# Mixture-of-experts head: where one expert's split, the mixer's parameters and the gate values are made

## The chip, the cores and the metric

The kernel runs on one core of a Trainium2 chip. The metric is the device time of one execution in microseconds; three runs of the kernel before took 1318.91 to 1320.59 us, median 1319.13. A profiled execution gives the trace from which all rows come.

## The reference

The block works on 2048 tokens of width 512 in float32, in three parts that each add to the residual x:

```
x = x + 0.5 * ffn(layernorm(x))      # first stage
x = x + mixer(layernorm(x))          # state-space mixer
x = x + 0.5 * ffn(layernorm(x))      # second stage

ffn(x):                              # 8 experts, 2 per token
    logits = x @ gate_w.T            # [2048, 8]
    top_w, top_i = top_k(logits, 2)
    top_w = softmax(top_w)
    out = sum over the 2 chosen e of top_w * (x @ expert_w[e] + expert_b[e])

mixer(x):                            # 32 heads of 64, 8 groups, 32 states
    z, xBC, dt = split((x @ W_in + b_in) * mup)
    xBC = silu(causal conv of 4 taps(xBC) + conv_b)
    dt = softplus(dt + dt_bias);  a = exp(-dt * exp(A_log))
    y = scan over tokens with decay a, + D * x;  y = y * silu(z)
    return group_rms_norm(y) * norm_w @ W_out + b_out
```

Both stages use the same expert weights.

## The kernel before

It is written per engine, each with its own order of instructions and semaphores; nothing is scheduled by a planner. Tokens are 16 tiles of 128, in 4 blocks (NQ = 4) of 4 tiles (QT = 4).

Float32 products are made as three float32r products of a high and a low part. For the eight experts' weights the high part is a conversion on ScalarE (`w_hi`, line 555: into `m.w[HI]`, counted by `w_hi_made` in quarters, KD = 4 to an expert), the low part a subtraction on VectorE (`w_low`, line 594: 128x2048 for one expert, `w_raw - high`). SyncE loads the raw weights (line 420), and once all eight low parts are made (`w_lo_made`) it stores both parts to memory for the second stage (line 429).

The first stage's head. VectorE makes the statistics of all four blocks (line 388), GpSimd the reciprocal roots. ScalarE normalises tile after tile; TensorE turns each tile (`head_turn`, line 1616), ScalarE copies it out of its bank (line 1686), and after each block TensorE makes the gate products and turns them (`head_gate`, `head_logits`, in the order of the list `HEAD_ORDER`, line 1597). Between tiles ScalarE makes the high parts of experts 0 to 2 in quarters, and behind the head those of 3 to 7 (line 581). VectorE takes the logits of a block (`choose`, line 660: sum, two largest, one-hot), and behind blocks 0, 1 and 2 makes the low part of experts 0, 1 and 2.

Routing (`route`, line 678), all on VectorE with short products on TensorE: counts and ranks (lines 499 to 501), the slot of each choice, one-hot tables (lines 708 to 717) that TensorE multiplies (line 509) into a table of tokens by slot. The table (line 729) releases GpSimd's gathers, the places (line 732) its scatters. Then come the gate values (lines 733 to 737): from the exponential that ScalarE made (line 587) the two weights of each token, used only where expert outputs are combined. In the first stage VectorE then makes the mixer's parameter columns (`parameters`, line 861: 17 small instructions that read bank 4, where TensorE's `parameters`, line 903, has turned the parameter rows, behind the rank products), and then the low parts of experts 3 to 7.

The input rows of these parameters lie in `m.eb`, where the expert biases (2 MB, one copy to each partition) are loaded once TensorE has turned them (`params_T`, line 457). VectorE widens one of them first (`widen_d`, line 855).

The expert loop has 39 slot tiles. GpSimd gathers a tile's 128 token rows (line 615), TensorE turns them (line 519), ScalarE makes the high part (line 592), VectorE the low part (line 748), TensorE does 12 products (line 530), VectorE adds the bias (line 757), GpSimd scatters the rows (line 609). Gathers run up to three tiles ahead. In the first stage TensorE turns tile 0 as soon as it is there, and enters the loop when `params_made` is set and `w_lo_made` is 8 (line 542). Behind the loop SyncE reads the rows back and VectorE combines them block by block (`combine`, line 774). The second stage takes the split weights from memory, and has its own head (`last_vector`, line 1723), which calls the same `choose`, `route` and `expert_vector`.

Of the kernel before, what the change touches and what calls it, by code (L numbers as in the profile page):

```python
# [26 lines left out]
ALU = mybir.AluOpType  # L27
# [4 lines left out]
D = 512  # L32
KD = D // P
# [79 lines left out]
def build(nc, hidden, w_in, b_in, conv_w, conv_b, a_log, d_param, dt_bias, norm_w, w_out, b_out,  # L113
          mup, gate_w, expert_w, expert_b, out):
    ctx = ExitStack()
    with ctx:
# [365 lines left out]

        def mix_tensor(pe, m, after_ranks=None):

            pe.wait_ge(masks_made, 1)
            for what, n in HEAD_ORDER:
# [4 lines left out]
                else:  # L491
                    head_logits(pe, m, n)
            expert_tensor(pe, m, after_ranks)

        def expert_tensor(pe, m, after_ranks=None):
            pe.wait_ge(m.sent_ready, m.at(1, 1))
# [4 lines left out]
            nc.tensor.matmul(banks[3][:, 0:P], ones16[:], cum, start=False, stop=True).then_inc(m.ranks_done, 1)  # L501
            if after_ranks:
                after_ranks()

            for n in range(2 * NT):
# [47 lines left out]
        def mix_scalar(act, m):  # L553
# [26 lines left out]
            act.wait_ge(nm.turned, HEAD_STEPS)  # L580
            for e in range(3, NE):
                w_hi(e)
# [43 lines left out]
        def mix_vector(dve, st, m, block_ready, after_norm, after_table):  # L626
# [19 lines left out]
            def low_part(e):  # L646
                dve.wait_ge(m.w_hi_made, m.at(KD * NE, KD * (e + 1)))
                w_low(nc.vector, m, e).then_inc(m.w_lo_made, 1)

            for q in range(NQ):  # L650
                choose(dve, st, m, q * QT, (q + 1) * QT, head_banks[q])
                if q < NQ - 1:
                    low_part(q)
            route(dve, st, m)
            after_table()
            for e in range(NQ - 1, NE):
                low_part(e)
# [20 lines left out]
        def route(dve, st, m):  # L678
# [53 lines left out]
            nc.vector.tensor_tensor(m.place[:], m.taken[:, 1, :], m.taken[:, 2, :], ALU.add).then_inc(m.table_ready, 1)  # L732
            dve.wait_ge(m.gate_exp, m.at(1, 1))
            st.then(nc.vector.tensor_scalar(m.gate_e[:, 2, :], m.gate_e[:, 1, :], 1.0, None, ALU.add))
            st.then(nc.vector.reciprocal(m.gate_e[:, 0, :], m.gate_e[:, 2, :]))
            st.did(nc.vector.tensor_scalar(m.gates[:, 0, :], m.gate_e[:, 0, :], 0.5, None, ALU.mult))
            st.did(nc.vector.scalar_tensor_tensor(m.gates[:, 1, :], m.gate_e[:, 0, :], 0.5, m.gate_e[:, 1, :], ALU.mult, ALU.mult))

        def expert_vector(dve, st, m):
# [28 lines left out]
            for u in range(U):  # L768
                if u < U - 1:
                    low(n, u + 1)  # L770
                result(n, u)


        def combine(dve, st, m, q):
# [1435 lines left out]
```

## Time and profile before

| | us |
|---|---|
| median of three runs | 1319.13 |
| lowest, highest | 1318.91, 1320.59 |
| the profiled execution | 1318.82 |
| its span in the trace | 1316.8 |
| VectorE busy in the span | 984.3 |
| TensorE busy in the span | 1116.3 |

Times in the trace are counted from the start of the span. The first stage's combination begins at 229.30, and the second stage turns its first slot tile at 1143.70; between them lies the mixer and the second stage's head. A row of the views in order of time gives start, duration, engine, line, operation, what it writes and reads, and in brackets how long the engine had been idle and what released it. VectorE instructions overlap by some 0.1 us, so durations are read from start to start where it matters.

### The profile page before, as it was taken

How to read it: one execution, taken by the hardware profiler on the slowest of the kernel's cores; microseconds unless marked ns; L12 is line 12 of the kernel's file. 1: busy time of each engine (PE TensorE's matmuls, PEld its weight loads, DVE VectorE, ACT ScalarE, POOL GpSimd, SP SyncE). 2: the span in 40 equal slices, each digit the busy share in tenths (PEclk: the TensorE clock that was granted, in tenths of full speed). 3: DMA queues.
4: the chain of work that ended last, by engine and by line, in shares of the span. 5: the costliest groups of instructions: out<-in, count | busy, mean ns of one | idle time of the engine just before them, and what ended most of it. 6: DMA issues, size and time to landing. Idle time of an engine off the chain costs nothing.

```text
span 1316.8 us, 26372 instructions
## 1 busy us (share of the span) xinstructions
PE 1116.3 (85%) x7747; PEld 886.2 (67%) x7748; DVE 984.3 (75%) x1596; ACT 568.4 (43%) x1285; POOL 304.1 (23%) x280
## 2 busy tenths in 40 slices
PE   4368995395879999999999999999999997499980
PEld 2246784384657778778777777787777784378860
DVE  5843332977678999998999999989989997534436
ACT  5511110458645454555546464645455455111110
POOL 1034553120001111111111111121111122266640
PEclk9779998697889999999999999999999998699995
DMA  9679545566683434333442423243334325885439
GB/s 357 230 299 413 168 163 165 204 115 159 206 213 91 113 95 117 106 92 95 120 106 74 125 88 114 84 117 106 99 96 120 82 82 198 311 332 165 159 122 380
DMA packets 113935, 213.33 MB, mean 162 GB/s; under 512 B 13759, under 2 KB 41003, under 8 KB 109511
## 3 DMA queue, kind: packets, MB, share of 16 engines
q1 hardware_dynamic: 96688, 150.59, 36.8%
q0 software_dynamic: 16896, 61.88, 14.4%
q14 instruction: 52, 0.42, 0.1%
q8 instruction: 21, 0.34, 0.1%
q10 hardware_dynamic: 278, 0.10, 0.0%
HBM read 149.60 MB, written 62.91 MB: 161 GB/s over the span
## 4 chain that ended last, share of the span: by engine, by line
PE 53%; DVE 27%; issue 10%; ACT 5%; DMA 3%; DVEq 1%; POOL 1%; SPq 0%; ACTq 0%; POOLq 0%
PE bank L530 16%; PE bank L1172 10%; PE bank L1078 10%; DVE x_c L1376 7%; PE bank L1041 3%; DVE xres L779 3%; PE bank L1105 3%; DVE wts L1398 3%; PE bank L519 2%; DVE x_c L1459 2%; DVE xres L1450 2%; PE bank L1090 2%; PE bank L1135 1%; DVE w_lo L1358 1%; DMA pair_rows<-mix_y_sb,mix_place 1%
## 5 line engine op out<-in xcount | busy, mean ns | idle before, releaser
L1078 PE MATMUL bank<-xn_hi,w_hi 128*128 128x512 f32 x512 | 207.8, 406 | 4.7 <-DVE w_lo L1358 4.7
L1078 PE MATMUL bank<-xn_lo,w_hi 128*128 128x512 f32 x512 | 201.1, 393 | 0.0
L1078 PE MATMUL bank<-xn_hi,w_lo 128*128 128x512 f32 x512 | 201.1, 393 | 0.0
L757 DVE TENSOR_TENSOR mix_y_sb<-bank,mix_eb 128x512 f32<-128x512 f32 x78 | 54.0, 692 | 171.8 <-issue 95.5
L1172 PE MATMUL bank<-wo_hi,y_both 128*128 128x512 f32 x512 | 169.0, 401 | 2.5 <-DVE y_both L1372 1.4
L1398 DVE TENSOR_TENSOR_SCAN wts<-a_flat,ident 128x512 f32<-128x512 f32 x128 | 163.2, 1276 | 4.0 <-DMA a_flat<-a_rows 4.0
L592 ACT CAST mix_xg_T_hi<-bank 128x512 fp32r<-128x512 f32 x78 | 45.8, 587 | 256.7 <-PE bank L519 256.7
L1376 DVE SCALAR_TENSOR_TENSOR x_c<-x_raw,par,x_c 128x512 f32<-128x512 f32 x192 | 143.2, 760 | 10.7 <-DVE x_c L1376 0.9
L1514 POOL TENSOR_TENSOR rs_grp<-v_grp,minus_half 128x4 f32<-128x4 f32 x32 | 58.6, 1831 | 358.8 <-DVE v_grp L1427 358.8
L1508 POOL TENSOR_TENSOR c_ring<-c_ring,e_ring 128x512 f32<-128x512 f32 x32 | 56.8, 1775 | 340.4 <-DMA e_ring<-e_rows 181.7
L1078 PEld LDWEIGHTS bank<-xn_hi,w_hi 128*128 128x128 f32 x512 | 97.0, 189 | 30.1 <-DVE w_lo L1358 5.1
L1172 PEld LDWEIGHTS bank<-wo_hi,y_both 128*128 128x128 f32 x512 | 97.9, 191 | 23.6 <-DVE y_both L1372 1.8
L615 POOL DMA_INDIRECT mix_xg<-xn_rows,mix_table x78 | 78.3, 1004 | 143.1 <-PE bank L519 73.3
L1300 ACT ACTIVATE x_tok<-bank,dt_tok 128x64 f32<-128x64 f32 x512 | 108.7, 366 | 5.6 <-issue 2.1
L1078 PEld LDWEIGHTS bank<-xn_hi,w_lo 128*128 128x128 f32 x512 | 97.0, 189 | 20.7
L1078 PEld LDWEIGHTS bank<-xn_lo,w_hi 128*128 128x128 f32 x512 | 97.1, 190 | 18.6
L530 PE MATMUL bank<-mix_w_all,mix_xg_T_hi 128*128 x312 | 102.6, 411 | 2.8 <-DVE mix_y_sb L757 1.9
L1172 PE MATMUL bank<-wo_lo,y_both 128*128 128x512 f32 x256 | 101.1, 395 | 0.0
L609 POOL DMA_INDIRECT pair_rows<-mix_y_sb,mix_place x78 | 77.1, 989 | 59.7 <-DVE mix_y_sb L757 52.4
L1450 DVE SCALAR_TENSOR_TENSOR xres<-bank,rs_grp,xres 128x512 f32<-128x512 f32 x128 | 89.5, 739 | 0.8 <-PE bank L1172 0.5
L1421 DVE TENSOR_TENSOR wts<-wts,g_in 128x1024 f32<-128x1024 f32 x64 | 78.2, 1223 | 5.3 <-DVE b_dec L1410 0.2
L530 PE MATMUL bank<-mix_w_hi,mix_xg_T_hi 128*128 x156 | 66.1, 423 | 8.4 <-issue 8.3
(265 smaller groups left out, 2119.7 us busy)
## 6 DMA issues: line engine op xcount, KB each, us to landing
a_flat<-a_rows SPq DMA_DIRECT2D x128, 256.0 KB, 3.7
w_raw<-in_L_attn_W_in_dram SPq DMA_DIRECT2D x36, 256.0 KB, 3.9
mix_w_raw<-in_L_ffn_expert_w_dram SPq DMA_DIRECT2D x8, 1024.0 KB, 11.7
xn_rows<-mix_xn SPq DMA_DIRECT2D x8, 1024.0 KB, 7.6
w_parts_hi<-mix_w_hi SPq DMA_DIRECT2D x8, 1024.0 KB, 20.6
w_parts_lo<-mix_w_lo SPq DMA_DIRECT2D x8, 1024.0 KB, 22.9
mix_w_raw<-pair_rows SPq DMA_DIRECT2D x8, 1024.0 KB, 10.3
g_rows<-g_stage SPq DMA_DIRECT2D x16, 512.0 KB, 3.2
```

The lines of the kernel that those rows point to most:

```text
L530: last = nc.tensor.matmul(out_banks[u][:], m.xg_T[px][:, u, k, :], m.weights(pw, e, k), start=(k == 0 and n == 0), stop=(k == KD - 1 and n ...
L609: nc.gpsimd.indirect_dma_start(pair_rows[:, :], bass.IndirectOffsetOnAxis(m.place[:, n:n + 1], 0), m.y_sb[:, n % U, :], None).then_inc(m.y ...
L615: nc.gpsimd.indirect_dma_start(m.xg[:, n % U, :], None, xn_rows[:, :], bass.IndirectOffsetOnAxis(m.table[:, n:n + 1], 0)).then_inc(m.xg_in ...
L1078: last = nc.tensor.matmul(banks[i % 2][:], w_grp[pw][:, i, k, :], xn[px][:, k, b.tb * BLK:(b.tb + 1) * BLK], start=(k == 0 and n == 0), st ...
L1172: last = nc.tensor.matmul(out_bank(b, i)[:], y_part[py][:, j, i * P:(i + 1) * P], wo[pw][:, j, :], start=(j == 0 and n == 0), stop=(j == C ...
L1300: last = nc.scalar.activation(x_tok[:, c, h * HD:(h + 1) * HD], half_banks[c // 2][:, first:first + HD], ACT.Copy, scale=dt_tok[:, ds(b.gr ...
L1376: ins = nc.vector.scalar_tensor_tensor(dst, src[:, k:k + BLK], w[k], dst, ALU.mult, ALU.add)
L1398: nc.vector.tensor_tensor_scan(wts[:, c, :], a_rep[:, c, :], ident4[:], 0.0, ALU.mult, ALU.add).then_inc(scan_done, 1)
L1421: nc.vector.tensor_tensor(w, w, g, ALU.mult).then_inc(wts_ready, 1)
L1450: nc.vector.scalar_tensor_tensor(row, out_bank(b, i)[:], rs_grp[:, b.par, i:i + 1], row, ALU.mult, ALU.add).then_inc(out_added, 1)
L1508: nc.gpsimd.tensor_tensor(c_ring[:, b.par, :], c_ring[:, b.par, :], e_ring[:, b.par, :], ALU.mult).then_inc(cdec_made, 1)
L1514: nc.gpsimd.tensor_tensor(rs_grp[:, b.par, :], v_grp[:], minus_half[:, 0:QT], ALU.pow).then_inc(rs_ready, 1)
```

## The change

- TensorE turns the mixer's parameter rows behind the logits of block 0 in place of behind the rank products.
- VectorE makes the parameter columns behind block 1's choices and expert 1's low part.
- Expert 3's high part is made by VectorE as a copy, behind expert 2's low part and ahead of block 3's choices, and its low part right behind it. ScalarE makes the high parts of 4 to 7 behind the head, and the counts that the low parts wait for are adapted.
- VectorE makes the low parts of 4 to 7 behind routing.
- The four instructions of the gate values leave `route` and stand behind the expert loop, in both stages. At the end of `route` VectorE waits for the place table instead.

```diff
--- before.py
+++ after.py
@@ -480,7 +480,7 @@
                 sp.dma_start(out_rows[:, a:e, :], xres[:, a:e, :]).then_inc(all_stored, 16)
             sp.wait_ge(all_stored, 16 * len(ends))
 
-        def mix_tensor(pe, m, after_ranks=None):
+        def mix_tensor(pe, m, after_ranks):
 
             pe.wait_ge(masks_made, 1)
             for what, n in HEAD_ORDER:
@@ -490,18 +490,17 @@
                     head_gate(pe, m, n)
                 else:
                     head_logits(pe, m, n)
-            expert_tensor(pe, m, after_ranks)
-
-        def expert_tensor(pe, m, after_ranks=None):
+                    if n == 0:
+                        after_ranks()
+            expert_tensor(pe, m)
+
+        def expert_tensor(pe, m):
             pe.wait_ge(m.sent_ready, m.at(1, 1))
             sent = m.sent[:, :, :].rearrange("p e t -> p (e t)")
             cum = m.cum[:, :, :].rearrange("p e t -> p (e t)")
             nc.tensor.matmul(banks[3][:, P:P + NE], ones16[:], m.cum[:, :, NT - 1], start=True, stop=True)
             nc.tensor.matmul(banks[3][:, 0:P], earlier16[:], sent, start=True, stop=False)
             nc.tensor.matmul(banks[3][:, 0:P], ones16[:], cum, start=False, stop=True).then_inc(m.ranks_done, 1)
-            if after_ranks:
-                after_ranks()
-
             for n in range(2 * NT):
                 pe.wait_ge(m.low_ready, m.at(2 * NT // HOT, n // HOT + 1))
                 pe.wait_ge(m.high_ready, m.at(2, n // NT + 1))
@@ -578,7 +577,7 @@
                 elif what == "gate":
                     head_part(act, m, n)
             act.wait_ge(nm.turned, HEAD_STEPS)
-            for e in range(3, NE):
+            for e in range(NQ, NE):
                 w_hi(e)
             expert_scalar(act, m)
 
@@ -644,16 +643,22 @@
             after_norm()
 
             def low_part(e):
-                dve.wait_ge(m.w_hi_made, m.at(KD * NE, KD * (e + 1)))
+                dve.wait_ge(m.w_hi_made, KD * (e + 1 if e < NQ - 1 else e))
                 w_low(nc.vector, m, e).then_inc(m.w_lo_made, 1)
 
             for q in range(NQ):
                 choose(dve, st, m, q * QT, (q + 1) * QT, head_banks[q])
                 if q < NQ - 1:
                     low_part(q)
+                if q == NQ - 3:
+                    after_table()
+                if q == NQ - 2:
+                    dve.wait_ge(m.w_in[NQ - 1], m.w_before + 16)
+                    where = slice((NQ - 1) * KD * D, NQ * KD * D)
+                    st.then(nc.vector.tensor_copy(m.w[HI][:, where], m.w_raw[:, where]))
+                    w_low(nc.vector, m, NQ - 1).then_inc(m.w_lo_made, 1)
             route(dve, st, m)
-            after_table()
-            for e in range(NQ - 1, NE):
+            for e in range(NQ, NE):
                 low_part(e)
             expert_vector(dve, st, m)
 
@@ -730,11 +735,7 @@
             st.did(nc.vector.scalar_tensor_tensor(m.taken[:, 2, :], m.taken[:, 0, :], 0.0, spare_row[:], ALU.is_equal, ALU.mult))
             st.then(nc.vector.scalar_tensor_tensor(m.taken[:, 1, :], m.taken[:, 0, :], float(TOKENS), m.taken[:, 1, :], ALU.add, ALU.add))
             nc.vector.tensor_tensor(m.place[:], m.taken[:, 1, :], m.taken[:, 2, :], ALU.add).then_inc(m.table_ready, 1)
-            dve.wait_ge(m.gate_exp, m.at(1, 1))
-            st.then(nc.vector.tensor_scalar(m.gate_e[:, 2, :], m.gate_e[:, 1, :], 1.0, None, ALU.add))
-            st.then(nc.vector.reciprocal(m.gate_e[:, 0, :], m.gate_e[:, 2, :]))
-            st.did(nc.vector.tensor_scalar(m.gates[:, 0, :], m.gate_e[:, 0, :], 0.5, None, ALU.mult))
-            st.did(nc.vector.scalar_tensor_tensor(m.gates[:, 1, :], m.gate_e[:, 0, :], 0.5, m.gate_e[:, 1, :], ALU.mult, ALU.mult))
+            dve.wait_ge(m.table_ready, m.at(2, 2))
 
         def expert_vector(dve, st, m):
             dve.sem_inc(m.y_ready, U)
@@ -769,7 +770,16 @@
                 if u < U - 1:
                     low(n, u + 1)
                 result(n, u)
-
+            gate_values(dve, st, m)
+
+
+        def gate_values(dve, st, m):
+            dve.wait_ge(m.gate_exp, m.at(1, 1))
+            st.then(nc.vector.tensor_scalar(m.gate_e[:, 2, :], m.gate_e[:, 1, :], 1.0, None, ALU.add))
+            st.then(nc.vector.reciprocal(m.gate_e[:, 0, :], m.gate_e[:, 2, :]))
+            st.did(nc.vector.tensor_scalar(m.gates[:, 0, :], m.gate_e[:, 0, :], 0.5, None, ALU.mult))
+            st.did(nc.vector.scalar_tensor_tensor(m.gates[:, 1, :], m.gate_e[:, 0, :], 0.5, m.gate_e[:, 1, :], ALU.mult, ALU.mult))
+            st.wait()
 
         def combine(dve, st, m, q):
```

## Rows read from the trace of the kernel before

**Rows 1.** The page: its first line, and the shares of its chain of waits by engine.

```profile
span 1316.8 us, 26372 instructions
...
PE 53%; DVE 27%; issue 10%; ACT 5%; DMA 3%; DVEq 1%; POOL 1%; SPq 0%; ACTq 0%; POOLq 0%
```

**Rows 2.** Busy time by stretch: us, PE, PEld, DVE, ACT, POOL busy (instructions), PEclk, DMA share, GB/s.

```profile
61.70:75.50 13.80, 1.11 (x4) 0.71 (x4) 13.48 (x28) 0.59 (x1) 6.46 (x4) 0.50 0.27 77
```

**Rows 3.** VectorE in order of time: start us, us, engine line operation.

```profile
38.18 2.29 DVE L597 TENSOR_TENSOR mix_w_lo<-mix_w_raw,mix_w_hi 128x2048 fp32r<-128x2048 f32 x1 [0.55 <-ACT mix_w_hi L559]
...
41.40 0.29 DVE L664 TENSOR_REDUCE mix_logits<-bank 128x32 f32<-128x128 f32 x1 [0.92 <-PE bank L1647]
...
43.46 2.29 DVE L597 TENSOR_TENSOR mix_w_lo<-mix_w_raw,mix_w_hi 128x2048 fp32r<-128x2048 f32 x1
...
45.66 0.28 DVE L664 TENSOR_REDUCE mix_logits<-bank 128x32 f32<-128x128 f32 x1
...
48.77 0.17 DVE L686 TENSOR_SCALAR mix_total_i<-bank 128x8 int32<-128x8 f32 x1 [0.44 <-PE bank L501]
```

**Rows 4.** All engines in order of time, from placing the slots to the loop.

```profile
61.61 0.20 DVE L732 TENSOR_TENSOR mix_place<-mix_taken 128x39 uint32<-128x39 f32 x1
...
62.38 0.17 DVE L868 COPY par<-bank 128x16 f32<-128x16 f32 x1
...
64.40 11.10 DVE L597 TENSOR_TENSOR mix_w_lo<-mix_w_raw,mix_w_hi 128x2048 fp32r<-128x2048 f32 x5 [0.15 <-DVE parb L892]
...
75.99 1.11 PE L519 MATMUL bank<-ident,mix_xg 128*128 128x128 f32 x4 [8.75 <-DVE mix_w_lo L597]
```

**Rows 5.** The chain of waits at the loop's start: start us, us, what.

```profile
77.89 5.04 PE bank L530 x12
...
83.36 2.78 PE bank L530 x12
...
1147.41 4.52 PE bank L530 x12
```

**Rows 6.** VectorE by line and form: count, busy us, mean ns, idle before and releaser.

```profile
L597 DVE TENSOR_TENSOR mix_w_lo<-mix_w_raw,mix_w_hi 128x2048 fp32r<-128x2048 f32 x8 | 18.0, 2288 | 0.9 <-ACT mix_w_hi L559 0.8 <-DVE parb L892 0.2
...
L2010 DVE TENSOR_SCALAR e_ring<-e_ring 128x512 f32<-128x512 f32 x1 | 0.4, 427 | 6.8 <-ACT e_ring L1914 6.8
...
L629 DVE CAST iota<-iota_p 128x128 f16<-128x128 f32 x1 | 0.2, 221 | 0.0
```

**Rows 7.** In order of time: TensorE and ScalarE in the head, ScalarE's last high part.

```profile
28.26 1.06 PE L1626 MATMUL bank<-ident,mix_xn 128*128 128x128 f32 x4
...
30.73 0.59 ACT L1686 COPY mix_xt<-bank 128x512 f32<-128x512 f32 x1
...
52.59 1.90 ACT L559 CAST mix_w_hi<-mix_w_raw 128x2048 fp32r<-128x2048 f32 x1 [0.59 <-DMA mix_w_raw<-in_L_ffn_expert_w_dram]
```

**Rows 8.** GpSimd's and TensorE's first slot tiles, in order of time.

```profile
62.34 1.21 POOL L615 DMA_INDIRECT mix_xg<-xn_rows,mix_table  x1 [39.75 <-DVE mix_place L732]
...
65.12 2.39 POOL L615 DMA_INDIRECT mix_xg<-xn_rows,mix_table  x1 [0.30 <-issue]
...
66.12 1.11 PE L519 MATMUL bank<-ident,mix_xg 128*128 128x128 f32 x4 [5.55 <-DMA mix_xg<-xn_rows,mix_table]
...
67.82 1.89 POOL L615 DMA_INDIRECT mix_xg<-xn_rows,mix_table  x1 [0.30 <-issue]
```

**Rows 9.** What SyncE's queue waited for, up to 80 us: total, times, longest.

```profile
SPq L458 <- PE bank L911: 8.5, 1, 8.5
```

**Rows 10.** In order of time: second stage's first tile, and both combinations.

```profile
1143.70 1.11 PE L519 MATMUL bank<-ident,mix_xg 128*128 128x128 f32 x4 [5.10 <-DMA mix_xg<-xn_rows,mix_table]
...
1145.54 0.69 DVE L748 TENSOR_TENSOR mix_xg_T_lo<-bank,mix_xg_T_hi 128x512 fp32r<-128x512 f32 x1 [5.02 <-ACT mix_xg_T_hi L592]
...
229.30 1.41 DVE L779 SCALAR_TENSOR_TENSOR xres<-mix_w_raw,gates,xres 128x512 f32<-128x512 f32 x2 [11.73 <-DMA mix_w_raw<-pair_rows]
...
1289.98 2.74 DVE L779 SCALAR_TENSOR_TENSOR xres<-mix_y_pick,gates,xres 128x512 f32<-128x512 f32 x4 [11.11 <-DMA mix_y_pick<-pair_rows]
```

## The prediction

> **What bounds the kernel now.** I read the page's totals and its chain first [rows 1]: TensorE carries about half of the chain, VectorE a quarter, and the profiled execution has a span of 1316.8 us. The change touches the first routing stage and moves four tiny instructions of each stage, so everything else is left to those places. The table by stretches comes next [rows 2]: in 61.70 to 75.50, from the finished slot table to the first expert, VectorE is busy 13.48 of 13.80 us, TensorE 1.11, ScalarE 0.59. That stretch is VectorE's alone.
>
> Then VectorE in order of time. After the low part of expert 1 starts at 38.18 it meets the logits of block 2 at 41.40, does the choices of block 2 and the low part of expert 2 (start 43.46), and goes straight into the choices of block 3 at 45.66 [rows 3]. From there to 75.4 it waits only 0.44 us, for the rank products. The slots are placed at 61.61, gate values follow, the mixer's parameters start at 62.38, five low parts at 64.40, and behind the last of them TensorE, idle for 8.75 us "by DVE mix_w_lo", turns the second slot tile at 75.99 [rows 4]; its first expert starts at 77.89 [rows 5]. The first tile had been turned at 66.12 already. So the loop starts when VectorE has done all of its work, and the change is worth what it takes out of VectorE's line between 38.18 and 75.4. Other engines count only if they become later than that line.
>
> **The change, part by part (VectorE's line).** Start to start, a low part takes 45.66 - 43.46 = 2.20 us.
>
> 1. Parameters. They take 64.40 - 62.38 = 2.02 us with their waits [rows 4], 17 instructions. They are moved behind expert 1's low part, which ends its turn at 38.18 + 2.20 = 40.38. VectorE was idle from there to 41.40, some 1.02 us. New start of block 2's choices: 40.38 + 2.02 = 42.40, so 1.00 us late, and 1.02 us of the old idle is used. Its logits (41.40) and ScalarE's high part of expert 2 are there by then.
>
> 2. Block 2's choices and expert 2's low part as before, 45.66 - 41.40 = 4.26: to 46.66.
>
> 3. Expert 3, split on VectorE. The low part, 2.20 us, is only moved. The high part is new here: ScalarE made it, off the path; now VectorE copies 128x2048 f32 into fp32r. The trace before has no such copy. Bounds: a two-input f32 operation of that size takes 2.29 us; a one-input f32 operation of 128x512 took 427 ns and a cast of 128x128 221 ns [rows 6], hence (427 - 221)/384 = 0.536 ns per element and 427 + 1536 x 0.536 = 1250 ns. I take 1.25, since those rows are one-input operations with SBUF on both sides as the copy is, and one of them converts. With 0.04 us for the wait between the two: 46.66 + 1.25 + 0.04 = 47.95, and block 3's choices start at 47.95 + 2.20 = 50.15, that is 4.49 us later than at 45.66. Its weights are no wait: ScalarE went through experts 3 to 6 right behind its own head work and waited for a load only at expert 7, at 52.59 [rows 7].
>
> 4. From block 3's choices to the place table the work is the same: 61.61 + 4.49 = 66.10. The rank products run 4.5 us later after a longer rest of TensorE; VectorE's 0.44 us wait for them could at most double, bound 0 to +0.4, I take 0, since the wait holds the semaphores as well as the products.
>
> 5. Gate values go. Behind the place operation only its own completion is waited for: 0.20 + 0.04 to 66.34. Before, parameters started at 62.38, that is 0.77 after 61.61; now 0.24, so 0.53 us is saved.
>
> 6. Four low parts instead of five: 66.34 + 4 x 2.20 = 75.14, against 64.40 + 5 x 2.20 = 75.40.
>
> The sum: -0.53 (gates) - 1.02 (idle used) + 1.29 (copy) = -0.26 us. With the copy at 2.29 it is +0.78.
>
> **What else moves.** TensorE makes the five parameter transposes behind block 0's logits instead of behind the rank products, which is ahead of the turn at 28.26. They take some 1 us (five transposes; the turn's four take 1.06). ScalarE is the busy engine there, and fetches that turn's bank only at 30.73 [rows 7], so the turn may end up to 30.7 where it ended 29.32: 1.4 us of room for 1 us. If it leaked through, block 1's logits would be late, and they stand in front of an idle stretch of VectorE. Price 0, at most +0.5 since block 1's logits are waited for and their delay could be passed on. The parameters' input row, widened by VectorE at about 21 us, is there long before. SP waited 8.5 us for these transposes before it requested the expert biases (2 MB) [rows 9]. Now it doesn't wait, and the request follows the load of expert 7 by 8.5 us less. The latter could be slowed by at most that: ScalarE, which started expert 7's high part at 52.59 and needs 1.90 us [rows 7], would end by 63.0; VectorE needs it at 66.34 + 3 x 2.20 = 72.9. Hidden with 10 us to spare; the biases are wanted only at 75. ScalarE loses one high part (1.9 us) that nobody waited for.
>
> The slot table is ready 4.49 us later, so the gathers start later, and now all of them beside low parts; before, the parameters stood there. The gather at 62.34 and the next ran beside short operations; the gather at 65.12 took 2.39 us with low parts running and ended 67.51, the one at 67.82 took 1.89 and ended 69.71 [rows 8]. Low parts began at 64.40, 66.60, 68.80: each gather ended 0.9 us behind the next beginning. I lay this pattern onto the new line, where low parts begin at 66.34, 68.54, 70.74, 72.94 and end at 75.14. Gather 1 starts at 62.34 + 4.49 = 66.83 and ends 69.4; gather 2 from 69.7 to 71.6; gather 3 from 71.9 to 73.8; gather 4 from 74.1 to 76.0. The first tile was on TensorE 66.12 - 63.55 = 2.57 us after its gather ended, so tile 1 is turned at about 72.0 and tile 2 has landed at about 74.2, against 75.7 when it is wanted. Slack 1.5 us, price 0; if it's used up, at most +1.
>
> The Trainium skill has a rule on exactly this, in "SBUF — State Buffer", section "Who interferes with whom": a VectorE instruction with two SBUF inputs contends with a GpSimd instruction that reads SBUF, and the one that comes second blocks for the whole instruction. The ends at 0.9 us behind a beginning agree with that. By the pattern of the rows the sum stays -0.26; by the rule at its harshest it is rival B's +4.7.
>
> The second stage and the ends of both. In the second stage the gate values stood in front of the first gathers: VectorE then waited 5.02 us, until 1145.54, for the first turned tile [rows 10]. Removing them there only lengthens that wait. Behind each expert loop, the four are added ahead of the combination, which waits 11.73 us and 11.11 us for rows to be read back [rows 10]: some 0.8 us (62.38 - 61.61) in 11 us of cover. Both terms 0. Nothing is queued behind them on VectorE that another engine waits for.
>
> TensorE's clock: it was granted 0.50 of full speed in the stretch before the loop [rows 2], the lower of the levels 1.2 and 2.4 GHz, and the first expert took 5.04 us against 2.78 for the second; in the second stage the first took 4.52, with its first turn 3.7 us ahead of it and not 11.8 [rows 5, 10]. Now the first turn comes at 72 and not at 66, nearer to the loop. So the first expert may cost between 4.5 and 5.04: a gain of 0 to 0.5. I take 0, and 2.26 as the far end.
>
> **Sum.** The loop starts 0.26 us earlier and everything behind it moves along. Profiled execution: 1318.82 us, of which 1316.8 span and 2.0 around it, so about 1318.6. The median of the runs before is 0.31 above that execution, 1319.13: 1319.13 - 0.26 = 1318.9 us. What this kernel can tell from no change is 0.2%, 2.6 us; the forecast is "within 0.2%".
>
> **Rivals.**
> A. The account above, with its small unknowns (copy up to +1.04, rank wait +0.4, logits +0.5, gather 2 up to +1, clock down to -0.5): between -1.3 and +1.7. Chance 0.82.
> B. Locked gathers, the slower side. Low parts follow each other without a gap, and GpSimd never gets in before the last one ends at 75.14. For: two of four gathers took about double. Against: both got in at the very next beginning. It decides when the first gather's end is later than about 72.5. Price: gather from 75.14, first turn 3.78 us later as 66.12 stood behind 62.34 (78.92), first expert 1147.41 - 1143.70 = 3.71 us after that turn: 82.63 against 77.89, +4.7 us: 1323.9. Chance 0.06.
> C. The clock rises before the first expert, since turning and loop stand closer: the first expert takes 2.78, -2.26; with -0.26 it makes -2.5: 1316.6. For: 4.52 in the second stage. Against: 4.52 is still slow. A little more from the second slot tile would pass 0.2%. Chance 0.08.
> D. The change doesn't do what it says: the freed time is not VectorE's alone, as biases or expert 7 land late and one of them replaces VectorE at 75. Loss would be what passes 75.1; from 10 us of slack that needs landing after 71. Chance 0.04, at 1320 to 1324.
>
> Faster by over 0.2%: 0.06 (most of C's tail). Slower: 0.08 (B and half of D). Same: 0.86. Range for 8 in 10: case A about 1318.9 with -1.3 and +1.7 and the spread of single runs (1318.91 to 1320.59): 1317.0 to 1320.9.
>
> **What would show it.** Parameters at 40.4 and no idle before block 2's logits; a VectorE copy of 128x2048 of 1.2 us at 46.7; block 3's choices at 50.1; four low parts from 66.3 to 75.1; gathers of about 2.4, 1.9, 1.9, 1.9 us; first expert at 77.6; unchanged waits of about 11 us before both combinations, reduced by 0.8. The forecast is wrong if the copy takes over 2.3 us, if TensorE waits at 75 for a DMA and not for a low part, or if the span moves while the first expert starts at 77.6: then the cause lies where I have put zero.

## The result: 0.43% slower, and none of it where the change works

| | before | after |
|---|---|---|
| median, five runs of each, side by side | 1319.9 us | 1325.55 us |
| lowest to highest | 1318.91 to 1322.83 | 1324.77 to 1326.68 |
| profiled execution, its span | 1318.82, 1316.8 | 1324.77, 1323.0 |

The ratio is 1.0043, with an interval of 1.0029 to 1.0058: 5.7 us slower (3.8 to 7.6). The forecast was no change, 1318.9 us.

**Profile after: the head came out as worked out.** VectorE of the changed kernel in order of time (start us, us, engine line operation, last in brackets the idle time before it and what ended it); these lines answer to [rows 3, 4]:

```profile
37.80 2.29 DVE L596 TENSOR_TENSOR mix_w_lo<-mix_w_raw,mix_w_hi 128x2048 fp32r<-128x2048 f32 x1 [0.55 <-ACT mix_w_hi L558]
40.01 0.17 DVE L878 COPY par<-bank 128x16 f32<-128x16 f32 x1
...
42.02 0.29 DVE L669 TENSOR_REDUCE mix_logits<-bank 128x32 f32<-128x128 f32 x1
...
46.28 1.22 DVE L658 CAST mix_w_hi<-mix_w_raw 128x2048 fp32r<-128x2048 f32 x1
...
65.68 0.20 DVE L737 TENSOR_TENSOR mix_place<-mix_taken 128x39 uint32<-128x39 f32 x1
65.91 8.89 DVE L596 TENSOR_TENSOR mix_w_lo<-mix_w_raw,mix_w_hi 128x2048 fp32r<-128x2048 f32 x4
```

The parameters fill the idle time ahead of block 2's logits (which no longer has a bracket), the copy takes 1.22 us, and the four low parts follow the place table at once. TensorE and GpSimd at the loop's start, answering to [rows 4, 5, 8]; first both from their views in order of time:

```profile
66.41 2.87 POOL L614 DMA_INDIRECT mix_xg<-xn_rows,mix_table  x1 [44.30 <-DVE mix_place L737]
...
73.74 1.89 POOL L614 DMA_INDIRECT mix_xg<-xn_rows,mix_table  x1 [0.30 <-issue]
```

```profile
75.26 1.11 PE L518 MATMUL bank<-ident,mix_xg 128*128 128x128 f32 x4 [2.45 <-DVE mix_w_lo L596]
```

then the chain of waits of the same stretch (start us, us, what):

```profile
77.24 5.18 PE bank L529 x12
...
82.86 2.78 PE bank L529 x12
```

The first expert starts at 77.24, where it started at 77.89 [rows 5]. Yet the span is 6.2 us longer. I followed both traces from landmark to landmark:

| start of | before | after | difference |
|---|---|---|---|
| first expert, first stage | 77.89 | 77.24 | -0.65 |
| first combination | 229.30 | 229.57 | +0.27 |
| the mixer's first residual add | 406.01 | 405.35 | -0.66 |
| the mixer's last block of adds | 1103.32 | 1106.35 | +3.03 |
| first expert, second stage | 1147.41 | 1150.46 | +3.05 |
| combination, second stage | 1289.98 | 1296.37 | +6.39 |
| the span's end | 1316.8 | 1323.0 | +6.2 |

The mixer, which the diff doesn't touch, became 3.7 us longer (701.0 against 697.3). The second stage's loop became 3.3 us longer in this pair of traces. That second figure can't be put down to the change: between these two landmarks before has 142.6 us and the changed kernel 145.9, but the other traces of this study have anything from 142.4 to 146.5, among them 146.4 in a kernel with the head of before and 143.7 in one with the changed order of work.

**The wait that is new.** The mixer is a loop over its eight weight groups; the first block and the last three stand outside, and one turn is four blocks. The waits of VectorE in the changed kernel, 410 to 1110 us (for what, us in total, times, longest):

```profile
DVE xres L1460 <- issue: 13.6, 6, 2.6
DVE state L1450 <- PE bank L1145: 11.7, 8, 1.6
...
DVE x_c L1469 <- PE bank L1145: 3.0, 2, 1.6
...
DVE w_lo L1368 <- issue: 1.6, 7, 0.2
```

The same view of the kernel before has no such wait of `w_lo`, and for the residual adds only the last two of these:

```profile
DVE x_c L1459 <- PE bank L1135: 13.2, 9, 1.7
DVE state L1440 <- PE bank L1135: 12.4, 8, 1.6
...
DVE xres L1450 <- PE bank L1172: 0.5, 1, 0.5
DVE xres L1450 <- POOL rs_grp L1514: 0.2, 1, 0.2
```

"issue" means that the engine waited for nothing that the profile shows. It is there six times, once at each turn back of the loop, ahead of the first VectorE instruction of the turn:

```profile
588.76 1.40 DVE L1460 SCALAR_TENSOR_TENSOR xres<-bank,rs_grp,xres 128x512 f32<-128x512 f32 x2
592.31 0.75 DVE L1460 SCALAR_TENSOR_TENSOR xres<-bank,rs_grp,xres 128x512 f32<-128x512 f32 x1 [2.15 <-issue]
```

All issue waits together come to 15.2 us, but the waits for TensorE's banks ahead of `x_c` fall from 13.2 to 3.0. Most of the new waiting thus takes the place of old waiting, and the mixer lost 3.7 us and not 15.2.

One more line of the page differs, among the DMA queues (queue, kind: packets, MB, share). Before, then after:

```profile
q14 instruction: 52, 0.42, 0.1%
```

```profile
q14 instruction: 82, 0.67, 0.2%
```

Thirty more packets of 8 KB; between 300 and 1100 us there are 73 against 42, five more a turn. So I suspected that VectorE's instructions arrive late: the change has the same 282 VectorE instructions in the mixer's loop, but the loop starts three instructions later in VectorE's code (537 against 534, counted in the built programs). By VectorE's instructions in the two traces the three are expert 3's copy, new on VectorE, and two more semaphore waits; the gate values and the parameters stood ahead of the mixer before as well, at other places. The Trainium skill has the mechanism, in "Runtime: NRT & Kernel Launch", section "Instruction fetch mechanics": an engine's instruction memory is a queue of two blocks of 16 KiB, and "A taken branch whose target isn't in the current 2-page window forces a DMA fetch of the target page before execution can continue". A loop of 282 instructions lies in two blocks of 256 or in three, by where it starts. The packets and the place of the waits in this trace agree with that.

The trace also has VectorE's sequencer, the part that hands out its instructions. From the branch at the turn back to the sequencer's next instruction it takes 0.25 to 0.31 us in the kernel before and 3.9 to 4.4 us in the changed one; the engine still has handed-out work for some 1.9 us of that, and the rest is the issue wait. Inside a turn of the changed kernel the sequencer stops some 0.35 us longer than before at three places, rows 28, 156 and 282 of the 282: the second is ahead of `w_lo`, the third is the branch itself.

### The profile page after: what moved, and what is told of

It reads as the page before. It is cut to its first block, busy times and chain, and to the rows that moved or that the text cites. A ratio compares the mean times of both kernels' runs of the same rounds, so it can differ in the third digit from the quotient of the medians.

```text
span 1323.0 us, 26374 instructions
## 1 busy us (share of the span) xinstructions
PE 1118.7 (85%) x7747; PEld 885.8 (67%) x7748; DVE 985.4 (74%) x1597; ACT 567.1 (43%) x1284; POOL 305.1 (23%) x280
## 4 chain that ended last, share of the span: by engine, by line
PE 52%; DVE 27%; issue 10%; ACT 4%; DMA 4%; DVEq 1%; POOL 1%; SPq 0%; ACTq 0%; POOLq 0%
PE bank L529 16%; PE bank L1182 10%; PE bank L1088 9%; DVE x_c L1386 7%; PE bank L1051 3%; DVE xres L789 3%; PE bank L1115 3%; DVE wts L1408 3%; PE bank L518 3%; DVE x_c L1469 2%; DVE xres L1460 2%; PE bank L1100 2%; PE bank L1145 2%; DVE w_lo L1368 1%; DMA pair_rows<-mix_y_sb,mix_place 1%
## 5 line engine op out<-in xcount | busy, mean ns | idle before, releaser
L1408 DVE TENSOR_TENSOR_SCAN wts<-a_flat,ident 128x512 f32<-128x512 f32 x128 | 156.4, 1223 | 3.6 <-DMA a_flat<-a_rows 3.6
## 6 DMA issues: line engine op xcount, KB each, us to landing
w_parts_lo<-mix_w_lo SPq DMA_DIRECT2D x8, 1024.0 KB, 22.2
```

What stands on the lines that cost most here:

```text
L1408: nc.vector.tensor_tensor_scan(wts[:, c, :], a_rep[:, c, :], ident4[:], 0.0, ALU.mult, ALU.add).then_inc(scan_done, 1)
```

## The experiments

The intervals are of medians against the kernel before, run in turn with it; its own runs spread from 1315 to 1325 us, so a single execution decides nothing by its time, but does by its waits and packets. "First expert" is the landmark of the first stage.

**First: is it the place of the code?** The edit is N empty semaphore increments on VectorE, between the first expert loop and the first combination, where VectorE waits 11 us anyway:

```
             first_vector(dve)
+            for _ in range(N):
+                dve.sem_inc(waited, 1)
```

The kernel before with 3 (the changed kernel's place, with none of its edits) and with 30; the changed kernel with 30; and the changed kernel with 30 and expert 3's high part back on ScalarE:

```
-            for e in range(NQ, NE):
+            for e in range(3, NE):
                 w_hi(e)
...
-                    st.then(nc.vector.tensor_copy(m.w[HI][:, where], m.w_raw[:, where]))
-                    w_low(nc.vector, m, NQ - 1).then_inc(m.w_lo_made, 1)
+                    low_part(NQ - 1)
```

> The kernel before, with three semaphore increments that nobody waits for on VectorE between the first expert loop and the first combination, in a wait of 11 us. Theory A (code position): the changed kernel is slower because its mixer loop on VectorE stands three instructions later in the code and each of the six turns back to the loop's start then waits some 2.1 to 2.6 us for instructions. Then this kernel, which has nothing else of the change, shows the same six waits ahead of the first residual addition, about 73 instruction packets of 8 KB in the mixer where the kernel before has 42, and is 3 to 6 us slower than before. Theory B (the moved work costs it: gathers, parameters or gate values): no change, within 1 us, and no such waits.

> The kernel before with 30 such increments at the same place. Theory A, if the waits come only for start positions in a narrow band: no waits, time as before within 1 us; if it is slower by 3 to 6 us with the waits in the trace, the band is wide. Theory C (any added instruction costs): slower than the kernel with three by some ten times its loss. Theory B: as before.

> The changed kernel with 30 such increments at the same place. Theory A with a narrow band: the six waits are gone and the time is that of the forecast, 0 to 1 us below before. Theory B: as slow as the changed kernel, +5 to +6 us.

> The changed kernel with the 30 increments, and expert 3's high part made on ScalarE again as in the kernel before, its low part still ahead of block 3's choices. VectorE's line loses the copy of 1.25 us: the first expert starts 1.2 us earlier than in the changed kernel, at about 76.0. Theory A: 1.5 to 2.5 us faster than before. Theory B: slower than before.

| | ratio | q14 packets, 300 to 1100 us | issue waits a turn |
|---|---|---|---|
| before with 3 | 1.0043 (1.0028 to 1.0058) | 72 | 2.1 us |
| before with 30 | 0.9999 (0.9987 to 1.0011) | 43 | none |
| changed with 30 | 1.0006 (0.9993 to 1.0019) | 43 | none |
| changed with 30, high part on ScalarE | 0.9994 (0.9981 to 1.0007) | 43 | none |

Three empty instructions in the kernel before make the changed kernel's whole loss, and thirty in the changed kernel take it away. The waits view of before with 3 has the changed kernel's two lines:

```profile
DVE xres L1450 <- issue: 12.2, 6, 2.1
...
DVE w_lo L1358 <- issue: 1.6, 7, 0.2
```

The edits themselves can't be told from no change. With the high part on ScalarE the first expert comes at 76.36, 0.9 us before the changed kernel's and 1.2 before that of its neighbour with 30 (77.60): the copy is a cost at that landmark, though none that the total shows. I had expected 1.5 to 2.5 us less than before for that kernel; its 0.8 us less can't be told from nothing.

**Second: where the band lies, and whose packets these are.** 1, 16 and 26 increments on VectorE; and 60 on ScalarE (`act.sem_inc`), whose loop in the mixer has 309 instructions.

> The kernel before with one semaphore increment on VectorE ahead of the first combination, to find the edge of the band: with none there are no waits at the turn of the mixer loop, with three there are six. If the loop's 282 instructions lie just inside two blocks of instructions before, one step more may or may not cross; waits in the trace (six, of about 2 us, ahead of the first residual addition of a turn) and about 73 packets of 8 KB in the mixer say crossed, 42 and none say not. Both are possible; a middle state (fewer or shorter waits) would speak against a block edge.

> The kernel before with 16 increments. If the positions with waits form one band behind the edge (the Trainium skill, 'Runtime: NRT & Kernel Launch', section 'Instruction fetch mechanics', puts a block at 256 instructions and two blocks in reach; by those figures, an estimate, 282 instructions need a third block for some 25 start positions), then 16 lies in it: six waits, +5 to +6 us as with three. If the three increments hit a single unlucky position, or the loss comes from something that three instructions displaced, there are no waits and the time is as before.

> The kernel before with 26 increments, near the far edge. By the same estimate the band ends some 25 positions behind its beginning; with 30 there were no waits. Waits say that the band is at least 24 wide (from 3 to 26), none that it is narrower. Either way the first expert starts at 77.4 to 77.9 us.

> The kernel before with 60 increments on ScalarE and none on VectorE. ScalarE's mixer loop has 309 instructions. The 42 packets of 8 KB that the mixer of the kernel before takes are either ScalarE's, because its loop lies over three blocks, and then they fall to a few here, or they stay at about 42. Time: within 0.2% of before in either case, as ScalarE waits for TensorE 4 us at the turn of its loop; if the time falls by over 2 us, ScalarE's turn was on the path.

With 1 it is like before (42 packets, no issue wait of the mixer's loop, one execution of 1318.09 us). With 26 there are 72 packets and two waits a turn; its one execution took 1331.51 us:

```profile
DVE wts L1398 <- issue: 13.2, 6, 2.8
...
DVE xres L1450 <- issue: 6.7, 6, 1.6
```

The band of places with extra packets is thus 24 to 28 wide. By the 256-instruction blocks of the Trainium skill ("Runtime: NRT & Kernel Launch", section "Instruction fetch mechanics") an estimate of the width is 25, the starts from which a loop of 282 reaches into a third block: the runs agree with that estimate. It gives the width and not the place. Counted from the start of VectorE's code, instruction 534 is 22 instructions into a block of 256, and a third block would be reached from 231 on, so the blocks must be counted from elsewhere. The sequencer shows the place. With 3 increments its extra 0.35 us stands right ahead of the branch, the loop's last instruction; with 16 and with 26 that stop stands at rows 271 and 260, and the others that show stand at 15 for 28 and at 133 for 156: 13 and 23 rows earlier, within two, as the loop was moved on. So 3 is the first start at which the loop reaches over that edge, and the band, from 3 to at least 26 and at most 29, is 24 to 27 wide.

With 60 on ScalarE the packets fell to 13 and the time stood (0.9996, 0.9981 to 1.001). So 29 of the 42 packets of before were ScalarE's, and they cost nothing that the time shows.

With 16 my expectation of 5 to 6 us more was wrong in sign: 0.9968 (0.9952 to 0.9984), with 73 packets and a wait a turn:

```profile
DVE xres L1450 <- issue: 6.4, 6, 1.3
```

A wait of 1.1 us a turn and 4 us *less*: something else had moved.

**Third: the same at other places.** The changed kernel with 13 (the loop where before with 16 has it), before with 10 and with 20:

> The changed kernel with 13 empty increments on VectorE between the first expert loop and the first combination, so that its mixer loop starts where it starts in the kernel before with 16. Theory (the place of the block edge in the loop sets the time, whatever stands ahead of it): about 73 instruction packets between 300 and 1100 us, short issue waits of about 1.1 us once a turn, and the ratio of the kernel before with 16: 0.995 to 0.998. Rival (the gain with 16 was an accident of that one program, or the moved work has its own cost in the mixers): 1.000 to 1.004.

> The kernel before with 10 empty increments on VectorE at that place. Theory: inside the band, so about 73 packets and six waits or more; the time hangs on which instruction of the loop the wait meets. Between the waits of 2.1 us at 3 (ratio 1.0043) and 1.1 us at 16 (ratio 0.9968) I expect a wait of 1.1 to 2.1 us and a ratio between the two, near 1.000. A rival that counts only the waits' sum gives 1.005 to 1.010 for every place in the band.

> The kernel before with 20 empty increments on VectorE at that place. Theory: inside the band (73 packets, a wait a turn or two); if a short wait is what shifts the engines into the shorter third block, the ratio is below 1 as with 16; if two waits a turn have begun as with 26, it is 1.004 to 1.010. I take the former, 0.997, with no great trust.

| increments on before | issue waits a turn | ratio |
|---|---|---|
| 3 | 2.1 + 0.2 | 1.0043 (1.0028 to 1.0058) |
| 10 | 1.1 to 1.9 | 0.9983 (0.9969 to 0.9998) |
| 16 | 0.8 to 1.3 | 0.9968 (0.9952 to 0.9984) |
| 16, as the changed kernel with 13 | 0.7 to 1.0 | 0.9994 (0.998 to 1.0009) |
| 20 | 0.6 to 1.7 + 0.8 to 1.7 | 1.0045 (1.0032 to 1.0057) |
| 30 | none | 0.9999 (0.9987 to 1.0011) |

The gain of the place 16 did not come back in full in the changed kernel (0.9994 for 0.9968; the intervals overlap between 0.998 and 0.9984, and the two ran on different chips, each beside the kernel before). With 20 I had taken 0.997; the second wait decided otherwise. So neither "each wait costs" nor "this place is good" holds.

**Fourth: the delay without the fetch.** The kernel before with 30, and a reduction of a constant on VectorE that nothing else needs, ahead of the first residual add of each turn (seven times, as it also runs where the loop is entered): 2,000 elements, 920 elements, or 1,160 elements there and again ahead of the block's first state.

```
             if not b.first:
+                if not isinstance(b.g, int) and b.k == 1:
+                    dve.wait_ge(ident4_made, GH)
+                    nc.vector.tensor_reduce(spare[:], ident4[:, None, 0:500].to_broadcast([P, 4, 500]), AX_X, ALU.add)
                 add_out(dve, b.plus(-1), QT - 1)
```

> The kernel before with 30 empty increments (ratio 0.9999, no issue waits), and one tensor_reduce of 2,000 elements (about 2.1 us by the 1,024-element products' 1.22 us) ahead of VectorE's first residual add of each turn of the mixer loop, six in all. It is a delay of the length and at the place of the issue wait of 2.1 us, with no instruction packet. Theory A (the wait costs by its length alone): the packets stay near 43, the mixer is 3 to 4 us longer and the ratio is 1.002 to 1.005. Rival B (the fetch costs something beside the wait, or the moved code changes something else): ratio 0.998 to 1.001.

> The same with 920 elements, about 1.0 us, the length of the issue wait with 16 increments. Theory A (other engines cover a delay below some 1.9 us at this place): ratio 0.996 to 1.0005, below 1 if the delay itself puts the third block of a turn at 22.2 us instead of 23.3. Rival (each us of VectorE's delay is a us of the loop): ratio 1.004.

> The same with two delays of 1,160 elements (about 1.3 us each) a turn, one ahead of the first residual add and one ahead of the first state of the block, as the two issue waits with 20 increments stand. Theory A: the first block of a turn takes 23.2 to 23.6 us instead of 22.0, the mixer 7 to 10 us more, ratio 1.004 to 1.007 as with 20 increments (1.0045). Rival B: 0.998 to 1.002.

They came to 2.23, 1.10 and 1.35 + 1.33 us, with 43 packets and no issue wait at the turn. Ratios: 1.0015 (1.0003 to 1.0028), 1.0005 (0.9991 to 1.0018), 1.005 (1.0032 to 1.0068). So a delay of 1.1 us a turn is hidden, one of 2.2 costs 2 us in all, somewhat under what I expected, and two of 1.3 cost 6.6 us, as the two waits with 20 increments do (the first block took 22.8 us, not the 23.2 and more expected). The last of the three has an issue wait of its own; its waits view has one line,

```profile
DVE wts L1422 <- issue: 1.5, 7, 0.4
```

some 0.2 us once a turn. Its 43 packets are those of the kernel with 30 alone, so no fetch is shown for it. No gain appears in any of them. What the changed kernel has beyond the 2.2 us delay is the 0.2 us ahead of `w_lo`. Times from one `v_grp` (once a block) to the next, per turn:

| | 1st | 2nd | 3rd | 4th block | turn |
|---|---|---|---|---|---|
| before | 22.0 | 22.4 | 23.3 | 22.4 | 90.0 |
| delay of 2.2 us | 22.4 | 22.2 | 23.3 | 22.4 | 90.3 |
| changed | 22.5 to 23.0 | 22.2 | 23.6 | 22.4 | 90.7 to 91.2 |
| before with 16 | 22.0 or 22.5 | 22.3 | 22.2 or 23.3 | 22.5 | 89.1 to 90.4 |

The 0.3 us in the third block is the wait at `w_lo`. But the third block can also take 22.2 us, and there lay the gain.

**Fifth: why the third block has two lengths.** VectorE and GpSimd of the kernel before in such a block, from their views in order of time:

```profile
639.46 1.29 DVE L1358 TENSOR_TENSOR w_lo<-w_raw,w_hi 128x512 fp32r<-128x512 f32 x2
640.66 2.30 DVE L1398 TENSOR_TENSOR_SCAN wts<-a_flat,ident 128x512 f32<-128x512 f32 x1
```

```profile
640.45 1.43 POOL L1508 TENSOR_TENSOR c_ring<-c_ring,e_ring 128x512 f32<-128x512 f32 x1 [8.46 <-DMA e_ring<-e_rows]
```

And before with 16, in a block of 22.2 us:

```profile
460.22 1.22 DVE L1398 TENSOR_TENSOR_SCAN wts<-a_flat,ident 128x512 f32<-128x512 f32 x1
```

```profile
460.65 1.87 POOL L1508 TENSOR_TENSOR c_ring<-c_ring,e_ring 128x512 f32<-128x512 f32 x1 [9.11 <-DMA e_ring<-e_rows]
```

Where GpSimd's product begins 0.2 us ahead of the scan, the scan takes 2.30 us; where it begins 0.4 us behind, the scan takes 1.22 and the product is the longer one. The Trainium skill states this in "SBUF — State Buffer", section "Who interferes with whom": a VectorE instruction with two SBUF inputs contends with a GpSimd instruction that reads SBUF, and the order of issue decides which one waits. These rows agree. The product waits for a load of `e_ring`, so a shift of a few tenths of a us between its landing and VectorE's line decides who is first. The page's row of the scans counts the meetings (busy us, mean ns; 128 scans), before, after, before with 16, and last a kernel with no meeting, which comes below:

```profile
L1398 DVE TENSOR_TENSOR_SCAN wts<-a_flat,ident 128x512 f32<-128x512 f32 x128 | 163.2, 1276 | 4.0 <-DMA a_flat<-a_rows 4.0
```

```profile
L1408 DVE TENSOR_TENSOR_SCAN wts<-a_flat,ident 128x512 f32<-128x512 f32 x128 | 156.4, 1223 | 3.6 <-DMA a_flat<-a_rows 3.6
```

```profile
L1398 DVE TENSOR_TENSOR_SCAN wts<-a_flat,ident 128x512 f32<-128x512 f32 x128 | 157.6, 1232 | 4.5 <-DMA a_flat<-a_rows 4.5
```

```profile
L1398 DVE TENSOR_TENSOR_SCAN wts<-a_flat,ident 128x512 f32<-128x512 f32 x128 | 155.4, 1215 | 3.9 <-DMA a_flat<-a_rows 3.9
```

Against 155.4 us with no meeting, and 1.08 us for each, that is seven in before, two with 16. In the changed kernel it is one, but the other six hit the second `w_lo` there:

```profile
457.45 2.37 DVE L1368 TENSOR_TENSOR w_lo<-w_raw,w_hi 128x512 fp32r<-128x512 f32 x2 [0.22 <-issue]
```

2.37 us for the two where before has 1.29. If the meeting is the cause, keeping GpSimd behind the scan must give 22.2 us in all seven blocks, whatever the place of the code:

```
             if not b.last:
                 pool.wait_ge(state_ready, b.count(QT - 1, QT - 1))
+                if weights_change(b, NQ - 1):
+                    pool.wait_ge(scan_done, b.plus(1).count(QT, 2))
                 decay_c(pool, b.plus(1))
```

> The kernel before, where GpSimd's product c_ring, in the last block of each weight group alone, also waits until VectorE's second scan of the next block is done. In the trace of before that scan takes 2.30 us instead of 1.22 in each of seven groups, where GpSimd's product began ahead of it, and the block takes 23.3 us; with 16 increments GpSimd began in the middle of the scan in five groups, the scan took 1.22 us and the block 22.2 us. Theory: the two instructions hold each other up, and who is first decides; then all seven blocks take 22.2 us, the next ones 0.1 us more, the mixer is some 7 us shorter, ratio 0.994 to 0.996. Rival (the long scan only stands with another cause, or GpSimd's later product becomes the wait): 0.998 to 1.003.

> The changed kernel with 30 increments and the same wait on GpSimd: the same, 0.994 to 0.996, with the first expert at 77.2 to 77.6; the best version if the moved work's 0.3 us is kept. Rival as above.

> The changed kernel with the wait on GpSimd, at its own place in the code. Theory: the issue waits (2.1 us at the turn, 0.2 us ahead of w_lo) stay and the scan's 1.1 us go, so the ratio is 1.0043 less 0.005: 0.999 to 1.001.

| | median | ratio to before | turn |
|---|---|---|---|
| before with this wait | 1312.19 | 0.9944 (0.9931 to 0.9957) | 89.1 |
| changed with 30 and this wait | 1314.8 | 0.9951 (0.9935 to 0.9967) | 89.1 |
| changed with this wait | 1318.18 | 0.9993 (0.9982 to 1.0003) | 89.3 to 89.8 |

The scan and GpSimd's product in before with this wait:

```profile
637.62 1.22 DVE L1398 TENSOR_TENSOR_SCAN wts<-a_flat,ident 128x512 f32<-128x512 f32 x1
```

```profile
639.09 1.30 POOL L1508 TENSOR_TENSOR c_ring<-c_ring,e_ring 128x512 f32<-128x512 f32 x1 [10.15 <-DVE wts L1398]
```

Both are short now. Beside the product VectorE has `x_c` operations with one large SBUF input and a bank, until a two-input one begins in the product's last 0.2 us (640.17, 1.30 us). All three ratios are in the ranges expected; only the first expert of the second kernel, at 77.88, is 0.3 us later than I had it. The first of the three is the fastest kernel of this study, 7 us faster than before and 13 faster than the changed one. The last against the second, 0.0042, is the price of the changed kernel's code position with the meeting out of the way, about the same as 1.0043 against 0.9999 with the meeting in it. Within these intervals the two effects add up.

## Why the prediction was wrong, point by point

- *Parameters, step 1.* Right: 40.01 for 40.38, the idle time used up, block 2's logits at 42.02 for 42.40. The line began 0.38 us earlier by itself (37.80 against 38.18).
- *Copy, step 3.* 1.22 us for 1.25; its neighbours in [rows 6] were the right ones.
- *Gate values, step 5.* 65.91 - 65.68 = 0.23 for 0.24. *Four low parts*: 8.89 us in their row, which ends at 74.80; counted from start to start as the forecast does, 65.91 + 4 x 2.20 = 74.71 for 75.14.
- *First expert.* 77.24 for 77.6. VectorE's own line, from the low part to TensorE's turn, took 37.46 us (75.26 - 37.80) against 37.81 (75.99 - 38.18): -0.35 for -0.26. The rest of the -0.65 is the start. Kernels with the head of before had this landmark between 77.25 and 78.43, so even -0.65 is within its spread. The mean of the five traces with the changed head is 77.52, that of the thirteen with the head of before 77.81: 0.29 earlier, for -0.26.
- *Gathers.* 2.87, 1.67, 1.88, 1.89 us for about 2.4, 1.9, 1.9, 1.9; rival B did not occur, none was locked out to the end of the low parts. TensorE waited at 75 for a low part, as before.
- *Clock.* The first expert took 5.18 us; the second 2.78. Rival C did not occur.
- *Gate values moved behind both loops.* As time they cost nothing: the combinations still wait, 11.08 and 10.92 us (11.73 and 11.11 before).
- *Case A's range.* Its terms upwards come to 1.04 + 0.4 + 0.5 + 1 = 2.94, so from -0.26 to +2.7 if all had come true, and not +1.7. Even that would not have reached the measured 5.7.
- *The step that failed* is the sentence ahead of the sum, "everything behind it moves along", and with it the first choice, that all but the head and the gate values "is left to those places". An instruction has a place as well as a time. Expert 3's copy and two more semaphore waits put VectorE's mixer loop three instructions further on: five more packets a turn, 2.1 to 2.6 us of waiting at each turn back and 0.2 in the third block, and a mixer of 701.0 us for 697.3. That term was put at nothing and stood in none of the rivals. The copy had been priced by its 1.25 us, and it is one of the three instructions. None of the four rivals was it, and D, "the change doesn't do what it says", had its price in the head. The last sentence of the prediction named the sign of it: the span moved while the first expert started where it should, so the cause lay where zero stood.

What was to be read beforehand: the loop's 282 instructions and the three more ahead of it are in the programs, and 42 instruction packets are in the trace of before. They would have shown that a loop a little longer than one block of 256 can be sensitive to its start. They would not have shown that this loop stood three short of the edge, which the count 534 does not give, nor the sign: at 10 or 16 increments such waits cost nothing.

**What is shown and what is not.** Shown by the runs: the code position alone makes the loss (3 increments make it, 30 take it away); a delay of 2.2 us without more packets makes about 2 of the 5.7 us; GpSimd's product ahead of the scan costs 1.1 us a turn, and keeping it back gives 7 us. Argued from block times, but not tested by itself: that the 0.2 us wait at `w_lo` makes another 2 us (0.3 us in seven blocks). These two make up what the mixer lost in the traces, 3.7 us in the changed kernel and 3.5 in before with 3. Not placed: the other 2 us or so of the 5.7, which lie outside the mixer in these traces, where single executions differ by more than that.

Partly explained: why the wait at the turn is shorter the further on the loop starts (means of 2.1 at 3, 1.6 at 10, 1.1 at 16). With 3 the sequencer's branch itself comes 0.35 us late; and its stop behind the branch is shorter further on, 3.8 to 4.0 us with 3, 3.2 to 4.1 with 10, 2.9 to 3.5 with 16. Why that stop differs is open. Open too is why with 16 the meeting fell out well in five of seven blocks, but in two only in the changed kernel with 13, at the same place. Where the two start within 0.2 us of each other, a small difference in a load's landing would be enough; that is not tested.

## What to carry to other kernels

When an edit adds or removes instructions ahead of a loop, write down the loop's length and how far its start moves, on each engine that is the bound; if it is a little longer than a block of instructions (here 282 against 256), an unrelated edit can cost or give back more than the edit itself. Before judging such an edit, run the old kernel with as many empty instructions, or the new one with some more: here that told in one pair that the edit was worth nothing and its place 0.43%. And where one instruction has two durations in a trace (1.22 and 2.30 us), ask what the other engine was doing beside it; the largest gain of this study came from that row and not from the change.

## What the hardware did that I had not expected

- At the turn back of a loop of 282 VectorE instructions, an issue wait of 2.1 to 2.6 us at one place, about 1.1 at another, two waits of 1.2 and 1.3 in the mean at a third and of 0.9 to 1.6 and 1.8 to 2.8 at a fourth, none with the loop 1 or 30 instructions from where it was. The band begins at 3 increments and ends between 26 and 29.
- Instruction fetches show as 8 KB packets of a queue of their own, about 5 more a turn. ScalarE's share of them (42 down to 13) had no effect on the time.
- VectorE's sequencer stops for 3.7 to 4.4 us at the turn back with the loop three instructions further on, and some 1.9 us of it are covered by work that it had already handed out.
- A delay of 1.1 us a turn on an engine that is busy for 554 of 600 us of the loop (92%) cost nothing that the time shows (1.0005, 0.9991 to 1.0018).
- A two-input scan or difference on VectorE takes 1.08 us more if a GpSimd product of two SBUF inputs began just before it, and none if it began 0.4 us after it; the product is then the longer one (1.87 us for 1.30).
